# Depthwise 7x7 bands on TensorE: band matrices stored output row by output row, their two edge input rows loaded in part, matmuls in three passes, and a reordered start

## What was changed

- `band` and its strip are held as output row, channel, part, column: 14 rows x 4 channels x 2 parts x 12 columns. TensorE still writes PSUM row by row inside a column, so it now steps over rows in `band` (96 elements, 192 bytes) in its innermost loop. `rband` likewise.
- For groups after the first, the 12 partitions of input rows 0 and 1 and the 12 of rows 18 and 19 load only two output rows each, in DMAs of their own, since the rest is zero from the first group. A chunk has five band DMAs where it had three.
- A chunk's bias and `rband` are loaded right behind its band, ahead of the stores and the loads of `x`.
- High x high of all tiles of a bank, then high x low of all, then low x high; before, the first two alternated tile by tile.
- Start: the strips are saved on SyncE's queue after three chunks of `x`, the bands of the three chunks loaded after chunks 4, 5 and 6 of `x`; 5 small weights loads instead of 8 on ScalarE's queue; 20 transposes to no purpose before the first ones; statistics steps of the first group placed as in the other groups.

```diff
-    LINE = CHUNK * 2 * IR
-    RLINE = CHUNK * IR
-    RECORD = OW * LINE
-    RUN = OW * LINE
+    LINE = CHUNK * 2 * OW
+    RLINE = CHUNK * (RW + 1)
+    RECORD = IR * LINE
+    RUN = ROWS * LINE
...
-        band = sb("band", [P, NCH, OW, CHUNK, 2, IR], fp16)
-        rband = sb("rband", [P, NCH, RW, CHUNK, IR], fp16)
+        band = sb("band", [P, NCH, ROWS, CHUNK, 2, OW], fp16)
+        rband = sb("rband", [P, NCH, ROWS, CHUNK, RW + 1], fp16)
...
+        def load_rows(eng, g, k, r0, r1, o0, o1):
+            dst = band[r0 * TW:r1 * TW, k, o0:o1, :, :, :].rearrange("p r c a w -> p (r c a w)")
+            eng.dma_start(dst, bass.AP(taps_strip.tensor, (g * NCH + k) * RECORD + (r0 + o0) * LINE,
+                                      [[LINE, r1 - r0], [1, TW], [1, (o1 - o0) * LINE]])).then_inc(band_loaded[k], 16)
         def load_band(eng, g, k):
-            dst = band[0:KP, k, :, :, :, :].rearrange("p r c a w -> p (r c a w)")
-            eng.dma_start(dst, bass.AP(taps_strip.tensor, (g * NCH + k) * RECORD,
-                                      [[1, IR], [LINE, TW], [1, RUN]])).then_inc(band_loaded[k], 16)
+            load_rows(eng, g, k, EDGE, IR - EDGE, 0, ROWS)
+            if g == 0:
+                load_rows(eng, g, k, 0, EDGE, 0, ROWS)
+                load_rows(eng, g, k, IR - EDGE, IR, 0, ROWS)
+            else:
+                load_rows(eng, g, k, 0, EDGE, ROWS - EDGE, ROWS)
+                load_rows(eng, g, k, IR - EDGE, IR, 0, EDGE)
...
             for e in range(AHEAD):
-                if e == BANDS_AT:
-                    wait_saved(sp)
-                    sp.dma_start(chan[:, :], ...)
-                    for k in range(NCH):
-                        load_band(sp, 0, k)
-                        load_bias(sp, 0, k)
-                        load_rest(sp, 0, k)
+                if e == SAVES_AT:      
+                    save()             # the six saves, which ScalarE's queue issued before
+                if e in BANDS_AT:      # {4: 0, 5: 1, 6: 2}
+                    k = BANDS_AT[e]
+                    if k == 0:
+                        wait_saved(sp)
+                        sp.dma_start(chan[:, :], ...)
+                    load_band(sp, 0, k)
+                    load_bias(sp, 0, k)
+                    load_rest(sp, 0, k)
...
                         wait(sp, half_done[1], g * CG + (k + 1) * CHUNK)
                         load_band(sp, g + 1, k)
+                        load_bias(sp, g + 1, k)
+                        load_rest(sp, g + 1, k)
...
-                    if not last_group(g):
-                        load_bias(sp, g + 1, k)
-                        load_rest(sp, g + 1, k)
...
-                mats = [band[0:KB, i // CHUNK, :, i % CHUNK, part, 0:ROWS] for part in range(2)]
-                rest = rband[0:KR, i // CHUNK, :, i % CHUNK, 0:ROWS]
+                mats = [band[0:KB, i // CHUNK, :, i % CHUNK, part, :].rearrange("p r w -> p w r") for part in range(2)]
+                rest = rband[0:KR, i // CHUNK, :, i % CHUNK, 0:RW].rearrange("p r w -> p w r")
...
-                    for t, col, cols, off in spans[h]:
-                        for part in range(2):
+                    for part in range(2):
+                        for t, col, cols, off in spans[h]:
...
+            for t in range(N_AWAKE):   # 20
+                nc.tensor.transpose(tps[:, 1, 0:P], ident[:, :], ident[:, :])
             transpose(0, 0)
             transpose(0, 1)
```

More of the change, by code:

```diff
@@ L38, in bass_groupnorm_dwconv_kernel @@
     CONST_AT = 96
+    EDGE = 2
+    N_BAND = 5
     NT_ACT = 6
@@ L43, in bass_groupnorm_dwconv_kernel @@
     NCH = CG // CHUNK
-    LINE = CHUNK * 2 * IR
-    RLINE = CHUNK * IR
-    RECORD = OW * LINE
-    RUN = OW * LINE
-    RWINDOW = RW * RLINE
-    RRECORD = 3 * REST * RWINDOW
-    TAIL = (TW - 1) * LINE + IR - 1
+    LINE = CHUNK * 2 * OW
+    RLINE = CHUNK * (RW + 1)
+    RECORD = IR * LINE
+    RUN = ROWS * LINE
+    RRECORD = 3 * REST * IR * RLINE
+    RRUN = ROWS * RLINE
+    TAIL = (IR - TAPS) * LINE + TW
     NT_FIRST = 4
@@ L66, in bass_groupnorm_dwconv_kernel @@
     NSTAT = NCH * PER
[L67 to L72, removed]
+    LATE = 3
+    SAVES_AT = NCH
+    BANDS_AT = {NCH + 1: 0, NCH + 2: 1, NCH + 3: 2}
+    N_AWAKE = 20
+    N_SMALL = 5
+    N_EARLY = 2 * PER
     LAST = GROUPS * CG - 1
     LAST_PIECES = ((0, 2), (2, 3), (3, 4))
[L77 to L81, removed]
+    SPREAD_AT = 5
+    VAR_AT = 5
+    ROOT_AT = 5
+    RECIP_AT = 6
+    SCALE_AT = 6
     PAD_STEPS = {6: (0, 0), 7: (0, 1), 9: (1, 0), 10: (1, 1)}
@@ L125, in bass_groupnorm_dwconv_kernel @@
             chcol = sb_early("chcol", [NB, CHUNK], fp32)
-            strip = sb_early("strip", [NB, OW, CHUNK, 2, IR], fp16)
-            rstrip = sb_early("rstrip", [NB, 3, REST, RW, CHUNK, IR], fp16)
-            bstrip = sb_early("bstrip", [NB, 2, OW, CHUNK, 2, IR], fp16)
-        band = sb("band", [P, NCH, OW, CHUNK, 2, IR], fp16)
-        rband = sb("rband", [P, NCH, RW, CHUNK, IR], fp16)
+            strip = sb_early("strip", [NB, IR, CHUNK, 2, OW], fp16)
+            rstrip = sb_early("rstrip", [NB, 3, REST, IR, CHUNK, RW + 1], fp16)
+            bstrip = sb_early("bstrip", [NB, 2, ROWS, CHUNK, 2, OW], fp16)
+        band = sb("band", [P, NCH, ROWS, CHUNK, 2, OW], fp16)
+        rband = sb("rband", [P, NCH, ROWS, CHUNK, RW + 1], fp16)
         y = sb("y", [P, 2, ROWS * WIDTHS[1]], fp32)
@@ L301, in load_rest @@
             eng.dma_start(dst, bass.AP(rest_strip.tensor, (g * NCH + k) * RRECORD,
-                                      [[RWINDOW, 3 * REST], [1, IR], [1, RWINDOW]])).then_inc(band_loaded[k], 16)
+                                      [[RLINE, KR], [1, RRUN]])).then_inc(band_loaded[k], 16)
         def store(eng, g, k, i0=0, i1=CHUNK, quarters=range(Q)):
@@ L319, in load, with save @@
                                  src).then_inc(x_loaded[slot][k], 16)
+            def save():
+                sp.wait_ge(strip_ready, 1)
+                sp.dma_start(bass.AP(taps_strip.tensor, 0, [[RECORD, NB], [1, RECORD]]),
+                              strip[:, :, :, :, :]).then_inc(strip_saved, 16)
+                sp.dma_start(bass.AP(taps_strip.tensor, NB * RECORD, [[LINE, 1], [1, TAIL]]),
+                              strip[0:1, :, :, :, :].rearrange("p r c a w -> p (r c a w)")[:, 0:TAIL]).then_inc(strip_saved, 16)
+                sp.wait_ge(rstrip_ready, 1)
+                sp.dma_start(bass.AP(rest_strip.tensor, 0, [[RRECORD, NB], [1, RRECORD]]),
+                              rstrip[:, :, :, :, :, :]).then_inc(rest_saved, 16)
+                sp.dma_start(bass.AP(rest_strip.tensor, NB * RRECORD, [[RLINE, 1], [1, (IR - TAPS) * RLINE]]),
+                              rstrip[0:1, :, :, :, :, :].rearrange("p b v r c w -> p (b v r c w)")[:, 0:(IR - TAPS) * RLINE]).then_inc(rest_saved, 16)
+                sp.wait_ge(chcol_ready, 1)
+                sp.dma_start(bass.AP(chan_dram.tensor, 0, [[CHUNK, NB], [1, CHUNK]]), chcol[:, :]).then_inc(chan_saved, 16)
+                sp.wait_ge(bstrip_ready, 1)
+                sp.dma_start(bass.AP(bias_strip.tensor, 0, [[RUN, NB], [NB * RUN, 2], [1, RUN]]),
+                              bstrip[:, :, :, :, :, :]).then_inc(bias_saved, 16)
             for dst, src, n in small[N_SMALL:]:
@@ L323, in _ @@
             for e in range(AHEAD):
-                if e == BANDS_AT:
-                    wait_saved(sp)
-                    sp.dma_start(chan[:, :], bass.AP(chan_dram.tensor, 0, [[0, P], [1, C]])).then_inc(chan_loaded, 16)
-                    for k in range(NCH):
-                        load_band(sp, 0, k)
-                        load_bias(sp, 0, k)
-                        load_rest(sp, 0, k)
+                if e == SAVES_AT:
[4 more added lines that the diff above has]
+                        wait_saved(sp)
+                        sp.dma_start(chan[:, :], bass.AP(chan_dram.tensor, 0, [[0, P], [1, C]])).then_inc(chan_loaded, 16)
+                    load_band(sp, 0, k)
+                    load_bias(sp, 0, k)
+                    load_rest(sp, 0, k)
                 wait_zeroed(sp, e)
@@ L386, in _ @@
                 for w in range(REST):
-                    taps = strip[:, OW - TAPS + PAD - w:, :, kind, IR - TAPS:]
-                    filled = nc.gpsimd.tensor_copy(rstrip[:, part, w, 0:TAPS - PAD + w, :, IR - TAPS:], taps)
+                    taps = strip[:, IR - TAPS:, :, kind, OW - TAPS + PAD - w:]
+                    filled = nc.gpsimd.tensor_copy(rstrip[:, part, w, IR - TAPS:, :, 0:TAPS - PAD + w], taps)
             filled.then_inc(rstrip_ready, 1)
@@ L472, in steps @@
             def steps(g):
-                late = 1 if g == 0 else 0
                 for i in range(CG):
@@ L489, in steps @@
                         rest_low(g2, i2 // CHUNK)
-                    if i - late == SCALE_AT and not last_group(g):
+                    if i == SCALE_AT and not last_group(g):
                         pool.wait_ge(recip_ready, g + 2)
@@ L543, in _ @@
```

(30 more changed lines are left out.)

## The program it belongs to

```python
def _gn(v, G=32, eps=1e-5):
    g = v.reshape(B_, G, C_ // G, H_, W_)
    m = jnp.mean(g, axis=(2, 3, 4), keepdims=True)
    s = jnp.var(g, axis=(2, 3, 4), keepdims=True)
    return ((g - m) / jnp.sqrt(s + eps)).reshape(v.shape)

def conv(x):   # dwconv: one kernel per channel, zero padding
    bias = (b77 + b53 + b35)[None, :, None, None]
    return (dwconv(x, w77, 3, 3) + dwconv(x, w53, 2, 1) + dwconv(x, w35, 1, 2)
            + dwconv(dwconv(x, w7w, 0, 3), w7h, 3, 0)
            + dwconv(dwconv(x, w5w, 0, 2), w5h, 2, 0) + bias)

x = x + conv(_gn(x))
```

## Where the time went without the edit

| | before |
|---|---|
| time, median of 3 runs | 1270.35 us |
| the profiled execution's own time | 1273.32 us |
| its span in the profile | 1271.5 us |
| PE (TensorE matmul) busy | 1194.0 us, 94%, 14656 matmuls |
| DVE (VectorE) / ACT (ScalarE) / POOL (GpSimd) busy | 1129.2 / 1037.6 / 1042.2 us |
| DMA, main queue | 135952 packets, 412.07 MB, 89.9% of 16 engines' span |
| DMA, mean over the span | 327 GB/s |
| chain that ended last | PE 33%, DMA 33%, SyncE's queue 26%, DVE 5% |

### Its profile

The page is one execution under the profiler, slowest core; times in us unless marked ns, Lnnn a source line. Parts: engine busy times, 40 slices in busy tenths (PEclk is TensorE's granted clock), DMA queues, the critical chain, the costliest instruction groups (busy, mean ns, idle before and its releaser), DMA issues.

```text
span 1271.5 us, 37631 instructions
## 1 busy us (share of the span) xinstructions
PE 1194.0 (94%) x14656; PEld 1180.1 (93%) x14656; DVE 1129.2 (89%) x1726; ACT 1037.6 (82%) x1195; POOL 1042.2 (82%) x1463
## 2 busy tenths in 40 slices
PE   0699999999999999999999999999999999999998
PEld 0699999999999999999999999999999999999997
DVE  6689999999999989898989889898989998989965
ACT  2578888888888888888888888888888888888886
POOL 5578888888888888888888888888888888888885
PEclk9899999999999999999999999999999999999999
DMA  9989999999999999999999999999999999999653
GB/s 356 293 299 347 348 359 344 351 355 347 353 340 338 332 334 336 335 334 333 340 342 329 330 337 339 335 334 329 347 329 343 341 340 334 332 337 337 255 203 153
DMA packets 137667, 416.40 MB, mean 327 GB/s; under 512 B 15347, under 2 KB 27092, under 8 KB 137492
## 3 DMA queue, kind: packets, MB, share of 16 engines
q1 hardware_dynamic: 135952, 412.07, 89.9%
q10 hardware_dynamic: 1540, 1.93, 0.4%
HBM read 258.24 MB, written 155.71 MB: 326 GB/s over the span
## 4 chain that ended last, share of the span: by engine, by line
PE 33%; DMA 33%; SPq 26%; DVE 5%; issue 2%; ACTq 0%; ACT 0%; POOL 0%; POOLq 0%
DMA rband<-rest_strip 30%; PE cps L800 16%; SPq L308 15%; PE tps L773 9%; SPq L318 8%; PE cps L811 7%; DVE xL L658 2%; DVE bns L630 2%; SPq L291 1%; SPq L296 1%; DMA xin<-in_x_dram 1%; DMA bias_strip<-bstrip 1%; DVE xin L665 1%; DMA bia<-in_L_conv_b_dram 1%; PE tps L770 1%
## 5 line engine op out<-in xcount | busy, mean ns | idle before, releaser
L800 PE MATMUL cps<-band,xT 122*128 122x168 f16 (+2 forms) x6912 | 642.8, 238 | 32.5 <-DMA rband<-rest_strip 31.9
L486 POOL TENSOR_TENSOR xin<-xin,y 128x490 f32<-128x490 f32 x383 | 436.9, 1141 | 167.6 <-ACT y L525 159.4
L800 PEld LDWEIGHTS cps<-band,xT 122*128 122x128 f16 x6912 | 524.0, 98 | 44.8 <-DMA rband<-rest_strip 44.4
L658 DVE TENSOR_TENSOR xL<-tps,xT 120x1152 f16<-120x1152 f32 x384 | 515.3, 1342 | 6.8 <-ACT xT L519 6.8
L519 ACT ACTIVATE xT<-tps 120x1280 f16<-120x1280 f32 x384 | 469.9, 1224 | 13.4 <-PE tps L770 13.1
L773 PE MATMUL tps<-ident,z 128*120 128x128 f32 x3456 | 443.1, 274 | 8.2 <-ACT z L512 4.9
L630 DVE BATCH_NORM_STATS2 bns<-xin 128x6 f32<-128x448 f32 x672 | 388.8, 614 | 49.1 <-DMA xin<-in_x_dram 48.7
L525 ACT ACTIVATE y<-cps,chan 128x490 f32<-128x490 f32 x383 | 256.7, 670 | 185.5 <-PE cps L811 185.5
L773 PEld LDWEIGHTS tps<-ident,z 128*120 128x120 f32 x3456 | 374.5, 138 | 9.3 <-ACT z L512 7.1
L512 ACT ACTIVATE z<-xin,norm 128x720 f32<-128x720 f32 x384 | 377.1, 982 | 0.4 <-PE tps L770 0.3
L811 PE MATMUL cps<-band,xL 122*128 122x168 f16 (+2 forms) x3456 | 368.5, 233 | 0.0
(11 more groups left out here) (73 smaller groups left out, 185.8 us busy)
## 6 DMA issues: line engine op xcount, KB each, us to landing
out_dram<-xin SPq DMA_DIRECT2D x380, 392.0 KB, 5.5
xin<-in_x_dram SPq DMA_DIRECT2D x192, 560.0 KB, 6.7
xin<-in_x_dram SPq DMA_DIRECT2D x192, 476.0 KB, 8.0
band<-taps_strip SPq DMA_DIRECT2D x96, 450.0 KB
rband<-rest_strip SPq DMA_DIRECT2D x96, 93.8 KB
band<-bias_strip SPq DMA_DIRECT2D x96, 7.5 KB
out_dram<-xin SPq DMA_DIRECT2D x4, 196.0 KB, 2.3
bias_strip<-bstrip ACTq DMA_DIRECT2D x1, 720.0 KB, 9.2
```

What stands on the lines that cost most here:

```text
L486: nc.gpsimd.tensor_tensor(xs, xs, y[:, i % 2, :].rearrange("p (r w) -> p r w", w=WIDTHS[1]), ALU.add).then_inc(sum_done, 1)
L658: nc.vector.tensor_tensor(xL[0:KP, i % 3, :], tps[0:KP, i % 2, 0:NT * P], xT[0:KP, i % 3, 0:NT * P], ALU.subtract).then_inc(lo_ready, 1)
L800: nc.tensor.matmul(dst[:, col:col + cols, :], xT[0:KB, i % 3, t * P:(t + 1) * P], mats[part][:, off:off + cols, :], start=(t, part) == (sp ...
```

## Forecast, written ahead of the run

The prediction took TensorE and DMA together to bound the kernel, with DMA deciding the pace later. Its sum was 1270 - 30 (loads) - 10 (three passes) - 6 (start), about 1224 us, range 1195 to 1258.

## Timing with the edit

The kernel now needs 191.1% more time.

The changed kernel takes 3698.94 us, median of 4 runs (3698.27 to 3699.25); the kernel before, run beside it, 1265.42 us (1260.4 to 1273.53). The ratio is 2.911, 95% interval 2.897 to 2.926. The profiled execution took 3698.96 us, its span is 3697.2 us.

What follows compares the result with a forecast made beforehand.

Steps and rivals of the forecast that it cites:

- the new moving read: TensorE's band reads, each element 192 bytes from the one before: no cost in the sum of the likeliest case.
- a rival at half the rate: Band matmuls read at half rate, some 70 ns more each, ending near 1950 us; slower by over 1% had chance 0.18.
- Loads: Band loads in all chunks: 19 to 20 MB of 412 less, so DMA no longer holds TensorE back; 30 us gained.
- TensorE's own pace as the next limit: Later stretches: with smaller loads TensorE's matmul pace, not DMA, sets the limit again; 45 us at most, 30 taken.
- Three passes: High and low band matmuls: without alternation 3 ns less each, 21 us on TensorE, of which 10 us gained.
- Start: Before the first band matmul: earlier bands save 4 us of the rband wait; with clock and smaller waits 6 us.

## Afterwards

### Why the prediction was wrong

**The main cause.** The change makes TensorE read its moving operand at a step of 192 bytes, so that no two elements that follow each other lie in the same 16 bytes of a partition, and a band matmul then starts every 280 ns where it took 72 to 75. With the 192-byte step put into the kernel before and nothing else changed, the time went from 1270 to 3676 us; with it taken out of the changed kernel and nothing else, it went from 3699 to 1275 us. Both ways of isolating it agree, so this is shown. (Two versions come back below: the changed kernel with its reads over neighbouring elements, 1275 us, and the same with the alternating passes and the old places of the statistics steps as well, 1231 us.) In the terms of one channel (9.52 us from one channel to the next in the changed kernel, against 3.04 us in the 1231 us version): 5.5 us are the 27 band matmuls and the `rband` one (7.52 against 2.00 us), 1.0 us the ten transposes (2.00 against 1.04), whose reads did not change and which ran at the lower clock. Times 384 that is 2490 us, on top of 1231: 3721, against 3699 measured.

**The step of the prediction that failed** is that the sum priced the new moving read at zero. The prediction named it ("every element of a band now lies 192 bytes from the one before, no row here prices that") and kept it out of the likeliest case, as a rival at half the rate that would end near 1950 us. The rival's mechanism was the true one and its size too small. Half rate is what a step of 8 bytes does: the kernel before with that step took 1988 us. At 16 bytes or 192 it is a quarter of the rate (1.69 to 1.78 ns an element for 0.45), and the clock falls on top of it. Absence of a price in the rows was taken for a low chance, where it should have widened the forecast: 27 of a channel's 38 matmuls, on the engine that is busy for 94% of the span, took the new step.

The Trainium skill has a rule that bears on it, in Advanced Engine Details and Errata, section SBUF Cachelines: SBUF has 16-byte lines, and an access pattern needs at least two hits on a line to keep full speed. By that rule the 192-byte step is slow, and the runs agree (3676 us). On the limit the runs differ: with two float16 elements in 16 bytes the kernel before took 1988 us; with four of them it took 1275 us, a ratio of 0.999, and the step was free. The measurement decides.

**Loads: right, and nearly in the size forecast.** The prediction took DMA off TensorE's path by 19 to 20 MB of smaller band loads. All queues together moved 20.2 MB less, and in both versions with neighbouring reads TensorE's wait for the band data fell from 31.9 us to 1.3 us. Loads and start were forecast at 36 us together; the 1231 us version gained 36 us on the kernel before run beside it, some 8 of them by the start, as said below.

**TensorE's own pace as the next limit: right once nothing else stood there.** In the 1231 us version TensorE has no idle time at all from 100 to 1100 us. It took 1231.16 us, a ratio of 0.972; without its term for the three passes the prediction's sum is 1234.

**Three passes: wrong in sign.** The prediction read the 75 ns between alternating high and low matmuls, against 72 in the low pass, as the price of writing the same columns twice in a row, and gave 10 us for three passes. With the passes (1275 us version) the ten high matmuls start 77.5 ns apart on average, and with the alternation back (1231 us version) 76.2, while the low pass stays at 72 in both. So the passes cost about 9 us and gained nothing, and alternation was not the cause of the 3 ns. What is stays open; no run changed the order alone, the statistics steps were moved with it.

**What the prediction did not look at: the statistics steps placed one channel later.** The change does more than to place the first group's steps as in the other groups: in every group after the first they now stand one channel later than they did. In the 1275 us version TensorE waits on average 0.5 us on GpSimd's `zr` and 0.4 us on VectorE's `xL`, each about once a group, 29 us in all; in the 1231 us version these waits are 4 us. The one on `xL` comes in the trace right behind two statistics steps of 0.72 and 0.68 us on VectorE; that the one on `zr` comes from the moved steps too is not shown apart. The waits and the passes together ate the gain: 1275 us with them, 1231 without.

**Start: right, and a little more than forecast.** The prediction gave 4 us to the earlier bands and 6 us to the start in all. The first band matmul starts at 36.6 us, against 46.6, in the 1231 us version. By 100 us that version has done 698 matmuls of the convolution where the kernel before had done 601; at 80.4 ns each that is 8 us. The clock was not held up, as the prediction had it: from 35 to 60 us the granted clock averages 0.86 in both, in spite of the 20 transposes to no purpose. In the changed kernel the first band matmul starts at 37.6 us, and ten microseconds do not show.

### What to carry to other kernels

When a layout is turned around to save DMA bytes, first write down the innermost step of every operand of the busiest engine, in bytes: here four float16 elements to each 16 bytes cost nothing, two doubled the time from one matmul to the next, one made it four times as long. If the new step has fewer than four to 16 bytes and no row prices it, run the old kernel with that step alone before forecasting anything else. And take retimed side work (here the statistics steps) apart from a change of loads: it can give back all that the loads bring.

### What the runs showed of the hardware

- A matmul whose moving read has one element in each 16 bytes keeps its pace while the granted clock changes. In the changed kernel eight band matmuls took 2.14 us in a stretch at 0.50 (from 2021.97) and 2.11 us in one at 0.86 to 1.00 (from 2031.47 to 2033.58), though the two levels differ by a factor of two. The windows of the two stretches (us; busy us and instructions of TensorE, its weight loads, VectorE, ScalarE, GpSimd; granted clock, DMA share, GB/s), and the second stretch's rows of the timeline:

```profile
2022.00:2024.00 2.00, 2.00 (x10) 0.98 (x9) 0.00 (x0) 1.24 (x1) 1.65 (x4) 0.50 0.40 135
```

```profile
2031.20:2032.00 0.80, 0.80 (x6) 0.53 (x5) 0.00 (x0) 0.39 (x2) 0.80 (x2) 0.86 0.98 381
2032.00:2033.00 1.00, 1.00 (x5) 0.41 (x4) 0.00 (x0) 0.90 (x1) 0.74 (x2) 1.00 1.02 422
2033.00:2034.00 1.00, 1.00 (x7) 0.64 (x6) 0.00 (x0) 0.00 (x0) 0.00 (x0) 1.00 1.01 413
```

```profile
2031.47 2.29 PE L818 MATMUL cps<-band,xT 122*128 122x126 f16 x8
2033.58 0.30 PE L837 MATMUL cps<-spread,same 128*128 128x12 f32 x2
```

  At this step the read sets the pace, and not the array's clock.
- The granted clock fell while TensorE was recorded as busy without a gap: 0.600 on average over the changed kernel, between 1.2 and 2.4 GHz with most of it at the lower, 0.592 with a step of 16 bytes, but 0.997 with 8 bytes. In the changed kernel nine transposes took 2.10 us in place of 1.15. The Trainium skill, in TensorE: Matmul & The Clock Gate, section What's actually happening, says that a monitor sets the clock by how busy TensorE has recently been. This trace does not bear that out by the busy share of its records: that share is 1.00 in every stretch read between 100 and 3200 us of the changed kernel, and the clock was at 0.60 and 0.61 there. The profile records a matmul with slow reads as busy for all of its time, so its busy share cannot tell slow reads from work at full pace.
- The price goes by 16 bytes and not by distance: 0.92 ns an element with two in 16 bytes, 1.78 with one, 1.69 with one at a step of 192 bytes, twelve times as far. Why 192 bytes is 5% quicker than 16 was not tried.
